# TensorE's instruction stream for the attention rows: 28 of 32 row pairs as a loop in place of 64 unrolled rows

### What is the reference?

```python
x = x + _L0_conv_ref(_ln_c(x), ...)           # LayerNorm over channels, then halo attention
t = _to_tokens(x)
t = t + _L0_ffn_ref(_ln_t(t), ...)            # LayerNorm by token, then the gated recurrence
x = _from_tokens(t, x)

# _L0_conv_ref: 8 heads of 32; queries in 8x8 blocks, keys and values in 14x14 windows (halo 3)
attn = jnp.einsum('bnqd,bnkd->bnqk', q * SCALE, k) + _pos_bias(q, height_rel, width_rel)
attn = jnp.where(mask[None, :, None, :], jnp.finfo(attn.dtype).min, attn)
attn = jax.nn.softmax(attn, axis=-1)
out = jnp.einsum('bnqk,bnkd->bnqd', attn, v)
...
out = jnp.einsum('bchw,oc->bohw', out, w_out) + b_out[None, :, None, None]

# _L0_ffn_ref, one step (xi, xf, xg, xo: the input's products with U, plus bias)
c_new = h * c + i_t * g_t
h_new = o_t * jnp.tanh(c_new)
```

### What does the change do?

TensorE's rows 0 to 3 and the first part of row 4 stay written out, as does the end from the last part of row 60. Between them is a loop of 28 passes over row pairs. Each pass runs last part of the even row, first part of the odd one, last part of the odd one, first part of the next even one. So the loop's edge lies between the two parts of a row, behind the projections of the queries and ahead of the scores of unit 6. In the loop `half` is a register and every semaphore target is worked out from it by `count`. The matmuls and their order are those of before; no other engine's code is changed.

```diff
+            def chain_rows():
+
+                for n in range(4):
+                    first_part((0, n))
+                    last_part((0, n))
+                first_part((0, 4))
+                with pe.Fori(2, ROWS // 2 - 2) as half:
+                    for n in range(2):
+                        last_part((half, n))
+                        first_part((half, n + 1))
+                for n in range(3):
+                    last_part((ROWS // 2 - 2, n))
+                    first_part((ROWS // 2 - 2, n + 1))
+                last_part((ROWS // 2 - 2, 3))
+
...
-            for n in range(ROWS):
-                first_part((0, n))
-                last_part((0, n))
+            chain_rows()
```

### What did one profiled run look like?

The page is one execution under the profiler, slowest core; times in us unless marked ns, Lnnn a source line. Parts: engine busy times, 40 slices in busy tenths (PEclk is TensorE's granted clock), DMA queues, the critical chain, the costliest instruction groups (busy, mean ns, idle before and its releaser), DMA issues.

```text
span 4402.2 us, 137546 instructions
## 1 busy us (share of the span) xinstructions
PE 4289.3 (97%) x52160; PEld 3381.3 (77%) x52160; DVE 2377.8 (54%) x4046; ACT 2670.1 (61%) x7799; POOL 1807.1 (41%) x1173
## 2 busy tenths in 40 slices
PE   5999999999999999999999998899999999999998
PEld 3676776676676776677667765799999999999997
DVE  1666666666666666666666665233333333333333
ACT  2777777777777777777777775344444444444443
POOL 2455555555555555555555544101222222222221
PEclk8999999999999999999999999899999999999999
DMA  3455555555555555555555554401022022021000
GB/s 120 129 141 138 138 140 140 132 145 137 135 145 135 136 146 131 141 136 140 139 140 136 142 131 124 154 0 77 0 114 114 0 114 105 10 114 76 38 38 39
DMA packets 737388, 485.37 MB, mean 110 GB/s; under 512 B 548859, under 2 KB 683003, under 8 KB 733309
## 3 DMA queue, kind: packets, MB, share of 16 engines
q1 hardware_dynamic: 737020, 479.59, 39.0%
HBM read 310.92 MB, written 168.57 MB: 109 GB/s over the span
## 4 chain that ended last, share of the span: by engine, by line
PE 96%; issue 1%; POOL 1%; DVE 1%; ACT 1%; POOLq 0%; ACTq 0%; DVEq 0%
PE ps L740 18%; PE ps L731 18%; PE ps L485 15%; PE ps L565 11%; PE ps L555 9%; PE ps L583 7%; PE ps L506 5%; PE ps L531 3%; PE ps L535 3%; PE ps L434 3%; PE ps L439 2%; PE ps L446 1%; ACT arena L827 0%; POOL arena L1185 0%; DVE arena L963 0%
## 5 line engine op out<-in xcount | busy, mean ns | idle before, releaser
L827 ACT ACTIVATE arena<-ps,arena 128x196 f32<-128x196 f32 x2048 | 841.5, 423 | 726.6 <-PE ps L565 538.0
L1185 POOL TENSOR_TENSOR arena<-arena 128x784 f32<-128x784 f32 x512 | 764.2, 1493 | 1207.7 <-DVE arena L969 1204.7
L888 ACT ACTIVATE arena<-ps,gate_bias 128x128 f32<-128x128 f32 x1824 | 571.2, 364 | 848.7 <-PE ps L740 848.7
L740 PEld LDWEIGHTS ps<-arena 128*128 128x128 f32 x7296 | 862.3, 192 | 18.1 <-DVE arena L1086 1.8
L740 PE MATMUL ps<-arena 128*128 128x128 f32 x7296 | 863.8, 275 | 1.9 <-DVE arena L1086 1.7
L731 PE MATMUL ps<-arena 128*128 128x256 f32 x3648 | 840.7, 380 | 12.0 <-issue 12.0
L731 PEld LDWEIGHTS ps<-arena 128*128 128x128 f32 x3648 | 672.1, 191 | 91.8 <-issue 12.4
L963 DVE TENSOR_REDUCE arena<-ps 128x4 f32<-128x784 f32 x512 | 499.1, 975 | 436.2 <-PE ps L555 431.1
L485 PE MATMUL ps<-arena 128*128 128x512 f32 x1536 | 721.2, 599 | 6.3 <-DVE arena L937 2.8
L817 ACT ACTIVATE arena<-arena 32x512 f32<-32x512 f32 x512 | 582.6, 1138 | 9.4
L1078 DVE TENSOR_TENSOR arena<-arena 128x256 f32<-128x256 f32 x304 | 129.3, 425 | 838.3 <-ACT arena L888 838.3
(11 more groups left out here) (58 smaller groups left out, 4238.8 us busy)
## 6 DMA issues: line engine op xcount, KB each, us to landing
arena<-v_scratch SPq DMA_DIRECT2D x1024, 98.0 KB
arena<-in_x SPq DMA_DIRECT2D x128, 512.0 KB, 4.3
arena<-k_scratch SPq DMA_DIRECT2D x256, 225.5 KB, 3.8
arena<-tn_scratch SPq DMA_DIRECT2D x9, 4096.0 KB, 21.4
k_scratch<-arena SPq DMA_DIRECT2D x64, 512.0 KB, 3.6
v_scratch<-arena SPq DMA_DIRECT2D x64, 512.0 KB, 5.0
t_scratch<-arena SPq DMA_DIRECT2D x256, 128.0 KB, 4.4
tn_scratch<-arena SPq DMA_DIRECT2D x256, 128.0 KB, 3.1
```

Source lines behind the costliest of these rows:

```text
L740: last = mm(ps[:, 3 * (r // 2 % 2) + k, lo:lo + COLS], w_h[:, k, kt, P * m:P * m + P], prev[:, kt, :], start=False, stop=(m == G - 1 and k ...
L827: last = copy(probs[u % BUFS][:, s, :], ps[:, S_BANK + s // 2, 256 * (s % 2):256 * (s % 2) + KEYS], ACT.Exp, bias=nmx[u % BUFS][:, s:s + 1 ...
L888: last = nc.scalar.activation(gate[k][:, COLS * m:COLS * m + COLS], ps[:, 3 * (r // 2 % 2) + k, COLS * (G * (r % 2) + m):COLS * (G * (r % ...
L1185: nc.gpsimd.tensor_tensor(probs[u % BUFS], probs[u % BUFS], rc[u % BUFS].unsqueeze(2).to_broadcast([P, HPG, KEYS]), ALU.mult)\
```

### How long did it take before?

| | before |
|---|---|
| median of 3 executions | 4403.92 us (4403.7 to 4404.1) |
| the profiled execution: its time / its span | 4404.1 us / 4402.2 us |
| granted TensorE clock, mean | 0.991 |
| TensorE matmul busy | 4289.3 us (97%) |
| weight loads (overlap matmuls) | 3381.3 us (77%) |
| ScalarE / VectorE / GpSimd busy | 2670.1 / 2377.8 / 1807.1 us |
| instruction queue q8 | 339 packets, 5.55 MB |
| chain that ended last | PE 96%, issue 1%, POOL 1%, DVE 1%, ACT 1% |

### What was expected?

The prediction took TensorE to bound the attention rows, with nothing to be won; 28 back edges at 0 to 0.3 us each added 0 to 8 us, most likely 3, giving 4407 us, range 4402 to 4442.

### What happened to the run time?

The edit cost 1.0% of the run time.

| | before | after |
|---|---|---|
| median | 4404.1 us (4403.7 to 4411.4) | 4451.56 us (4447.5 to 4456.5) |
| ratio, 95% interval | | 1.0104 [1.009, 1.0119] |
| span of the profiled execution | 4402.2 us | 4449.4 us |
| granted TensorE clock, mean | 0.991 | 0.990 |
| instruction queue q8 | 339 packets, 5.55 MB | 383 packets, 6.28 MB |

The kernel is 1.04% slower, some 47 us. All of it arises in the attention rows: the recurrent stage starts 47.85 us later, and the span is 47.2 us longer.

A forecast was written before the change was run, and what follows sets the result against it.

The forecast's parts named there:

- what bounds the stage: Attention rows: TensorE sets the time, busy 999.29 us from 1000 to 2000 us; no stall a loop could remove.
- the 5.1 us: Stretch from 1000 to 2000 us: the sum given for TensorE's largest wait there.
- register targets cost little: 28 of 32 row pairs: semaphore targets from the loop's register fit behind queued matmuls, nearly as in the recurrent stage.
- the mechanism and the place: 28 back edges behind the query matmuls: long body, about 0.17 MB a pass, fetched anew; jump not read ahead.
- the balance of cover and fetch: At each back edge: about 4 us of fetch covered, leaving 0 to 0.3 us, 28 times; most likely 3 us.
- the cover: Ahead of the jump: eight 512-column query matmuls, 3.60 us, and transposes, 1.08 us, if the sequencer runs that far ahead.
- The range: Whole kernel: predicted time 4407 us, range 4402 to 4442 us.
- The rival in the prediction: Loop: fetch 1 us over cover, or register arithmetic showing at every row; 4432 us; chance of slower 0.44.
- faster was rightly held unlikely: Whole kernel: chance of faster given as 0.05.
- slower should have been ahead of no change: Whole kernel: chance of slower given as 0.44, of within 0.2% as 0.51.

The follow-up runs named there:

- the small loops: Kernel before, rows written out, plus a two-pass loop of one long-met wait at each edge's place in rows 4 to 58: 4407.3 us, ratio 0.9999.

### Why was the prediction wrong?

**The outcome.** The kernel became 1.04% slower (4404.1 to 4451.56 us) because 27 taken back edges of TensorE's long loop each hold its sequencer for 3.4 to 4.3 us, of which the queued matmuls cover about 2.6 us. The 39 us of idle at those edges are the bulk of the 47 us.

**Right: what bounds the stage, and that nothing could be won.** The prediction said that TensorE sets the time in the attention rows and that the unrolled code shows no stall a loop could remove. After the change the matmuls cost the same; a row without an edge is 41.53 us long, as before. One reading was off, harmlessly: the 5.1 us given as TensorE's largest wait between 1000 and 2000 us is that wait's sum over 300 to 2700 us. In the stretch itself the only wait is one of 0.7 us.

**Right in the main: register targets cost little.** It expected the arithmetic of the semaphore targets to hide behind queued matmuls. With the loop rearranged to two passes of 28 rows, every target still from a register but only one jump taken, the kernel took 4413.3 us, 1.0013 [1.0003, 1.0022] of the kernel before. The one jump is 2 us of that. The rest is at most a few microseconds over 56 rows.

**Right: the mechanism and the place.** It named cold jumps over a long body, with about 0.17 MB of instructions to a pass, as what could cost. In the trace the idle time sits only ahead of the first scores behind the loop's edge. With 28 jumps added at the same place in the unrolled code, each back to an instruction just executed, the taken branches took 0.211 to 0.367 us and the time stayed (4407.3 us, ratio 0.9999). In the long loop the taken branches have a median of 3.85 us, and the one that falls through takes 83 ns. The trace has 44 more instruction packets than before, and within each of the 27 taken branches one starts, 2.3 to 2.8 us before the branch ends. The Trainium skill says in "Runtime: NRT & Kernel Launch", section "Instruction fetch mechanics", that a taken branch to code outside the sequencer's small buffer must wait for a DMA fetch; the trace agrees, with medians of 3.85 us for a taken branch of the long loop and 0.218 us for one of the small loops. The Trainium skill's "Advanced Engine Details and Errata", section "Control Flow Timing", gives a compare-and-branch about 108 ns; here a branch took 76 or 83 ns where it fell through and 0.218 us (median) where it jumped to code at hand, on either side of that figure, and 3.85 us where the code had to be fetched.

**Wrong: the balance of cover and fetch.** The prediction set about 4 us of cover against a fetch near 3.7 us, the landing time of a data transfer, and summed to 0 to 0.3 us an edge, 3 us in all, 4407 us. The fetch was nearly as assumed: the taken branches last 3.4 to 4.3 us, median 3.85. The term mis-sized was the cover. It had counted all queued work at the edge, eight transposes (0.9 us) and eight 512-column matmuls (3.5 us), as if the sequencer reached the jump before the first of them ran. In the trace the branch began 0.9 us after the first of those 512-column matmuls, at all 27 edges. That leaves 3.53 - 0.9 = 2.6 us. The sum with the measured terms: 3.85 us of branch, less 2.6 us of cover, plus about 0.25 us from its end to the first matmul, is 1.5 us an edge; the trace has 39 / 27 = 1.45 us.

**Why the sequencer came no sooner.** The prediction overlooked a wait in the program. Before the last four of the eight matmuls the sequencer waits until VectorE has emptied a bank, and VectorE does so only while the first four run. The register instruction just ahead of the branch starts 47 to 50 ns after that semaphore's event at all 27 edges (61 ns with four more matmuls behind the same wait). The wait costs TensorE nothing by itself, since the four matmuls in front of it are still running, but it takes 0.9 us of them and the transposes out of the cover. This is read from the code and the trace; no run moved the wait.

**The cover was shown by moving it both ways.** With four more 512-column matmuls (1.72 us) queued ahead of the edge, the branch took as long (median 3.850 us) but the idle fell to 1.7 us in the whole run; the kernel took 4462.5 us, which is the kernel before (4410.1 us in that series) plus 48.2 us of added matmuls and only 4 us more. With the edge moved to the end of a row, where 0.3 us of matmuls was left when the branch began, the idle rose to 4.35 us an edge and the kernel took 4609.0 us. The part of the branch that was covered, its duration less the idle, was about 0.1 us there, 2.44 us in the changed kernel, and 4.14 us with four more matmuls wherever any idle was left.

**The range.** It ended at 4442 us. The rival in the prediction, a fetch that outlasts the cover by 1 us at each edge, gave 4432 us; the real excess was 1.45 us. With the price of a cold jump not in the trace and a cover that was only assumed, faster was rightly held unlikely, but slower should have been ahead of no change.

**Where the rest went.** From one row's query projections to the next row's, a row without an edge takes 41.53 us in both kernels. A row with an edge is longer by its idle time and 0.25 us more at nearly every edge: 39 and 7 us over 27 edges. Three of these rows are another 1.7 us longer, 5 us in all; the granted clock was low in them (0.85 and 0.81 in the two 5 us windows from 1050 us, 0.66 in those from 2190 and 2445 us). That makes 51 us. About 3 us go back, because the kernel before has 2 us of longer rows of its own and came to these rows 1 us later: 48 us, against 47.85 us at the start of the recurrent stage. The low clock at 1050 us stands right behind an edge; the other two come over 30 us behind one, and the kernel with the small loops had three such windows too (0.60 from 1075, 0.66 from 2160, 0.79 from 2330 us) with 1.4 us of idle from 360 to 2600 us. So those two are not shown to be a cost of the loop.

### What carries over to other kernels?

When straight-line code of an engine that sets the time is folded into a loop, price the taken back edge as a branch of about 4 us if the body is far longer than what stays at hand (here 0.17 MB a pass). Take off only the work that is still queued when the sequencer reaches the branch, not all the work in front of it in the program. A semaphore wait shortly ahead of the branch sets that moment: look when it is met. Choose few passes with long bodies (one edge cost 2 us of idle, 27 cost 39 us), and put the edge behind much queued work: the same loop was 47 us slower than straight code with its edge behind the big matmuls and 199 us slower with it behind small ones. Register targets for semaphores are cheap as long as the engine has queued work.

### What was not expected of the hardware?

- A taken jump over the long body held TensorE's sequencer for 3.3 to 5.3 us wherever it stood, against 83 ns for the same branch not taken and 0.211 to 0.367 us for taken jumps in a loop of one wait.
- The sequencer reached the jump about 0.9 us after the first of the big matmuls had started, with eight of them queued as well as with twelve, because it had just passed a wait for VectorE. The lead over TensorE was about 2.6 us and 4.3 us of matmuls.
- With the edge at the end of a row, the idle stretch of about 4.3 us was followed at all 27 edges by matmuls at the lower clock level: granted 0.75 in the window from 1065 to 1070 us, transposes of 1.94 us in place of 1.08. After 0.9 to 1.9 us of idle in the changed kernel that happened at one edge of 27, where the transposes took 1.91 us.
